# Last pairs of a scan kernel: single-number operations, a new order on ScalarE, and one scan's x in another buffer

### Which function is being tuned?

```python
def s5(x, ...):                       # once for each direction
    Lambda_bar = exp(Lam * Delta); B_bar = ((Lambda_bar - 1) / Lam)[:, None] * B_tilde
    Bu = x @ B_bar.T
    xs = associative_scan(h[t] = Lambda_bar * h[t-1] + Bu[t])
    return gelu(real(xs @ C_tilde.T) + D * x, approximate=False)

x = layernorm(x + s5_fwd(x) + flip(s5_bwd(flip(x))))
w = clip(round(weight / scale), -1, 1) * scale      # scale = max(mean(abs(weight)), 1e-5)
return layernorm(x + einsum('bsi,oi->bso', x, w))
```

### Which lines change?

Five things are changed. VectorE's `r_var` and `neg_mean` operations of the last pairs, on 128x2 elements, become two operations of 128x1 each. In steps 32 to 35 ScalarE does `high` of the next pair (the split of the sums, `s_hi`) after `gelu`, `seeds` and `states_high` and no longer before them. In step 31 `states_high` comes after `gelu` and `seeds`. The x of scan 29 (`OTHER`) is loaded into the visits' buffer `x_a`, which is no longer used by then, and scan 31's load waits for scan 27 and not for scan 29. ScalarE scales and splits the first pair (`scaled`, `high`) in step 9 ahead of its `states_high`, and no longer after step 9. GpSimd's and TensorE's lists keep their order.

```diff
--- before.py
+++ after.py
@@ -221,6 +221,7 @@
         setup_step, pool_step, scale_ready = sem("setup_step"), sem("pool_step"), sem("scale_ready")
 
         xa_loaded, xb_loaded = ([sem(f"{n}_loaded_{k}") for k in range(2)] for n in ("xa", "xb"))
+        xc_loaded = sem("xc_loaded")
         x_hi_ready, x_lo_ready, x_used = sem("x_hi_ready"), sem("x_lo_ready"), sem("x_used")
         u_done = sem("u_done")
         in_products, rotated = sem("in_products"), sem("rotated")
@@ -270,6 +271,18 @@
                 return q // 2 + 1 if q % 2 == 0 else None
             return (q + 1) // 2 if q % 2 and q + 1 < NV and (q + 1) // 2 > (LEAD - 1) // 2 + 1 else None
 
+
+        OTHER = NUMBER[TAIL[0]]
+
+        def xb_of(n):
+            return x_a[:, :, :] if n == OTHER else x_b[:, n % 2, :, :]
+
+        def xb_arrived(eng, n):
+            if n == OTHER:
+                eng.wait_ge(xc_loaded, 16)
+            else:
+                eng.wait_ge(xb_loaded[n % 2], 16 * (n // 2 + (n < OTHER or n % 2 != OTHER % 2)))
+
         block = ctx.enter_context(nc.Block())
 
         @block.sync
@@ -284,12 +297,20 @@
 
             def load_for_scan(n):
                 b, c, _ = SCANNED[n]
-                if n >= 2:
+                if n == OTHER:
+                    sp.wait_ge(x_lo_ready, 2 * NB * NK)
+                    sp.dma_start(xb_of(n), x_d[NK * b + c]).then_inc(xc_loaded, 16)
+                    return
+                if n == OTHER + 2:
+
+                    sp.wait_ge(seeded, HB * (n - 3))
+                    sp.wait_ge(added, 2 * (n - 3))
+                elif n >= 2:
 
                     sp.wait_ge(seeded, HB * (n - 1))
                     if opens(SCANNED[n - 2]):
                         sp.wait_ge(added, 2 * (n - 1))
-                sp.dma_start(x_b[:, n % 2, :, :], x_d[NK * b + c]).then_inc(xb_loaded[n % 2], 16)
+                sp.dma_start(xb_of(n), x_d[NK * b + c]).then_inc(xb_loaded[n % 2], 16)
 
             def store(pair):
                 f, half = divmod(pair, 2)
@@ -536,7 +557,7 @@
 
             def seeds(n, e):
                 d = SCANNED[n][2]
-                act.wait_ge(xb_loaded[n % 2], 16 * (n // 2 + 1))
+                xb_arrived(act, n)
                 if n == 0 and e == 0:
                     act.wait_ge(primed, 2)
                     act.wait_ge(out_weights_loaded, 32)
@@ -545,7 +566,7 @@
                     act.wait_ge(gelu_ready, 2 * n + e)
                 for k in range(2):
                     h = 2 * e + k
-                    nc.scalar.activation(py[:, k, :], x_b[:, n % 2, h, :], ACT.Identity,
+                    nc.scalar.activation(py[:, k, :], xb_of(n)[:, h, :], ACT.Identity,
                                          scale=d_sb[:, d, h:h + 1]).then_inc(seeded, 1)
 
             def gelu(n, e):
@@ -630,6 +651,9 @@
                 if splits(q):
                     x_high(splits(q), 0)
                     x_high(splits(q), 1)
+                if q == LEAD - 1:
+                    scaled(PAIRS[LEAD])
+                    high(PAIRS[LEAD])
                 if scan_of(q):
                     states_high(NUMBER[scan_of(q)])
                 if n is not None:
@@ -641,8 +665,6 @@
                     seeds(Y_OF[q + 1], 0)
                 if q == 1:
                     out_weights_high(B_)
-            scaled(PAIRS[LEAD])
-            high(PAIRS[LEAD])
             for q in range(LEAD, TAIL_AT + 1):
                 n = Y_OF[q]
                 if splits(q):
@@ -654,9 +676,12 @@
                     x_high(splits(q), 1)
                 scaled(PAIRS[q + 1])
                 high(PAIRS[q + 1])
-                states_high(n + 1)
+                if q < TAIL_AT:
+                    states_high(n + 1)
                 gelu(n, 1)
                 seeds(n + 1, 0)
+                if q == TAIL_AT:
+                    states_high(n + 1)
                 final(PAIRS[q])
             for q in range(TAIL_AT + 1, ALONE):
                 n = Y_OF[q]
@@ -665,11 +690,11 @@
                 if q > TAIL_AT + 1:
                     final(PAIRS[q - 1])
                 scaled(PAIRS[q + 1])
-                high(PAIRS[q + 1])
                 gelu(n, 1)
                 if scan_of(q):
                     seeds(n + 1, 0)
                     states_high(n + 1)
+                high(PAIRS[q + 1])
             scaled(PAIRS[ALONE + 1])
             for q in range(ALONE, END + 1):
                 if q < END:
@@ -793,7 +818,7 @@
                 total = g[:, G_SLOT[s[0:2]], h, :]
                 pool.wait_ge(gelu_ready, 2 * n + e + 1)
                 if opens(s):
-                    other = x_b[:, n % 2, h, :]
+                    other = xb_of(n)[:, h, :]
                 else:
                     pool.wait_ge(added, 2 * NUMBER[(s[0], s[1], 1 - s[2])] + e + 1)
                     other = g2[:, e, :, :]
@@ -1028,8 +1053,10 @@
                     op = V.bn_aggr(mv_r[:, k, :], stats_r[:, k, :])
                 op.then_inc(r_moments, 1)
                 dve.wait_ge(r_moments, late + 1)
-                V.tensor_scalar(r_var[:, pair % 2, :], mv_r[:, :, 1], EPS, eps_2[:, 0:1], ALU.mult, ALU.add)\
-                 .then_inc(r_term, 1)
+                for k in range(2):
+                    op = V.tensor_scalar(r_var[:, pair % 2, k:k + 1], mv_r[:, k, 1:2], EPS, eps_2[:, 0:1],
+                                         ALU.mult, ALU.add)
+                op.then_inc(r_term, 1)
 
             def tile_stats(pair, k):
                 dve.wait_ge(ff_done, 2 * pair + k + 1)
@@ -1044,10 +1071,11 @@
                 dve.wait_ge(r_term, pair - PAIRS[TAIL_AT])
 
                 dve.wait_ge(shift_ready, pair)
-                V.tensor_scalar(neg_mean[:, :], mv[:, :, 0], -1.0, None, ALU.mult)
-                V.tensor_scalar(var[:, 0:1], mv[:, 0, 1:2], r_var[:, pair % 2, 0:1], None, ALU.add)
-                V.tensor_scalar(var[:, 1:2], mv[:, 1, 1:2], r_var[:, pair % 2, 1:2], None, ALU.add)\
-                 .then_inc(var_ready, 1)
+                for k in range(2):
+                    V.tensor_scalar(neg_mean[:, k:k + 1], mv[:, k, 0:1], -1.0, None, ALU.mult)
+                for k in range(2):
+                    op = V.tensor_scalar(var[:, k:k + 1], mv[:, k, 1:2], r_var[:, pair % 2, k:k + 1], None, ALU.add)
+                op.then_inc(var_ready, 1)
 
             def final(pair, k):
                 tile = 2 * pair + k
```

### Where does the old version spend its time?

The page is one execution under the profiler, slowest core; times in us unless marked ns, Lnnn a source line. Parts: engine busy times, 40 slices in busy tenths (PEclk is TensorE's granted clock), DMA queues, the critical chain, the costliest instruction groups (busy, mean ns, idle before and its releaser), DMA issues.

```text
span 562.7 us, 7038 instructions
## 1 busy us (share of the span) xinstructions
PE 521.2 (93%) x2316; PEld 415.5 (74%) x2316; DVE 467.3 (83%) x665; ACT 398.2 (71%) x635; POOL 447.6 (80%) x262
## 2 busy tenths in 40 slices
PE   2899999969999999999999999999999998788995
PEld 1677877748887888777887888787888886566773
DVE  8979999994879777997879777998779769986696
ACT  4554544667879778877878778777878777477762
POOL 7795985986879878797879889797879867789763
PEclk9899999999999999999999999999999999899998
DMA  6624433422534433343433433243443240531233
GB/s 224 224 77 149 142 112 120 133 91 76 180 120 149 150 113 117 114 144 112 162 139 131 156 126 112 110 152 113 153 147 112 75 149 2 186 113 38 76 112 112
DMA packets 20099, 70.70 MB, mean 126 GB/s; under 512 B 2400, under 2 KB 3424, under 8 KB 15712
## 3 DMA queue, kind: packets, MB, share of 16 engines
q1 hardware_dynamic: 20064, 70.27, 35.8%
HBM read 53.48 MB, written 16.78 MB: 125 GB/s over the span
## 4 chain that ended last, share of the span: by engine, by line
PE 61%; DVE 19%; POOL 9%; ACT 6%; issue 4%; DMA 0%; POOLq 0%; ACTq 0%; DVEq 0%
PE py L383 8%; PE py L375 8%; PE py L377 8%; PE pu L355 7%; PE pu L350 7%; PE pu L345 7%; PE pf L421 6%; PE pf L416 6%; PE pf L403 3%; DVE pu L973 3%; POOL rstd L780 2%; POOL st_lo L773 2%; DVE r_var L1031 2%; ACT res L612 1%; ACT g L569 1%
## 5 line engine op out<-in xcount | busy, mean ns | idle before, releaser
L375 PE MATMUL py<-st_hi,ct_hi 128*128 128x512 f32 x256 | 105.5, 412 | 9.3 <-ACT st_hi L532 5.8
L377 PE MATMUL py<-st_hi,ct_lo 128*128 128x512 f32 x256 | 102.4, 400 | 0.0
L569 ACT ACTIVATE g<-py 128x1024 f32<-128x1024 f32 x64 | 65.2, 1018 | 49.5 <-PE py L383 49.5
L800 POOL TENSOR_TENSOR g<-g 128x1024 f32<-128x1024 f32 x32 | 80.6, 2523 | 24.3 <-ACT g L569 24.2
L800 POOL TENSOR_TENSOR g<-g,x_b 128x1024 f32<-128x1024 f32 x32 | 78.9, 2465 | 20.9 <-ACT g L569 20.9
L773 POOL TENSOR_TENSOR st_lo<-st,st_hi 128x1024 fp32r<-128x1024 f32 x32 | 79.5, 2485 | 13.7 <-ACT st_hi L532 13.7
L787 POOL TENSOR_TENSOR s_lo<-g,s_hi 128x1024 fp32r<-128x1024 f32 x32 | 77.5, 2421 | 15.2 <-ACT s_hi L587 15.2
L548 ACT ACTIVATE py<-x_b,d_sb 128x512 f32<-128x512 f32 x128 | 83.4, 683 | 6.7 <-DMA x_b<-x_dram 0.9
L945 DVE TENSOR_TENSOR prod<-pu,tab 128x1024 f32<-128x1024 f32 x32 | 39.2, 1224 | 58.9 <-PE pu L355 57.8
L350 PE MATMUL pu<-x_hi,bt_lo 128*128 128x512 f32 x256 | 80.8, 397 | 4.9 <-POOL bt_lo L751 2.5
L345 PE MATMUL pu<-x_hi,bt_hi 128*128 128x512 f32 x256 | 81.4, 400 | 1.0 <-ACT x_hi L526 0.7
(11 more groups left out here) (134 smaller groups left out, 1009.2 us busy)
## 6 DMA issues: line engine op xcount, KB each, us to landing
x_b<-x_dram SPq DMA_DIRECT2D x32, 1024.0 KB, 5.0
x_a<-x_dram SPq DMA_DIRECT2D x32, 512.0 KB, 3.7
out_dram<-res SPq DMA_DIRECT2D x64, 256.0 KB, 2.0
g<-bt_dram SPq DMA_DIRECT2D x2, 512.0 KB, 5.8
g<-ct_dram SPq DMA_DIRECT2D x1, 1024.0 KB, 8.8
g<-wt_dram SPq DMA_DIRECT2D x1, 1024.0 KB, 8.5
par<-par_dram SPq DMA_DIRECT2D x1, 3.0 KB, 1.6
d_sb<-d_dram SPq DMA_DIRECT2D x1, 4.0 KB, 9.3
```

The source lines that it names most:

```text
L375: nc.tensor.matmul(py[:, k, :], ct_hi[:, 2 * d + c, P * h:P * h + P], st_hi[:, c, :], start=False, stop=False, skip_group_check=True)
L377: nc.tensor.matmul(py[:, k, :], ct_lo[:, 2 * d + c, P * h:P * h + P], st_hi[:, c, :], start=False, stop=False, skip_group_check=True)
L800: nc.gpsimd.tensor_tensor(total, total, other, ALU.add).then_inc(added, 1)
```

### What were the times without the change?

| what | before |
|---|---|
| median of 3 runs (lowest, highest) | 565.34 us (565.03, 565.85) |
| the profiled execution | 564.48 us |
| its span in the profile | 562.7 us |
| TensorE matmul busy | 521.2 us (93%) |
| VectorE busy | 467.3 us (83%) |
| GpSimd busy | 447.6 us (80%) |
| ScalarE busy | 398.2 us (71%) |
| chain that ended last: TensorE, VectorE, GpSimd, ScalarE | 61%, 19%, 9%, 6% |

### What did the forecast say?

TensorE was taken as the bound through steps 10 to 31, VectorE in the last six pairs. Terms -2.4 - 2.0 + 4.9 + 0.9 = +1.4 us gave 566.7 us, between 563.6 and 569.2 us.

### What happened to the run time?

Slower: a run takes 1.2% more time than it did.

The changed kernel takes 572.91 us (median of 4 runs, 571.49 to 573.03) against 565.6 us before (565.03 to 566.99). The ratio is 1.0121, with a 95% interval from 1.0105 to 1.0137: 7.3 us slower, where +1.4 us was forecast. The profiled execution took 573.03 us, its span in the profile 571.2 us.

A forecast was written before the change was run, and what follows sets the result against it.

The forecast's parts named there:

- the first pair: Steps 10 to 31, TensorE the bound: scaling and splitting moved ahead gains 2.4 us that should last, at most 2.7 us.
- the price of that order: Steps 33 and 34: s_hi behind st_hi delays s_lo, then st_lo comes 2.4 us later; 4.9 us lost over both steps.
- step 32: VectorE was late here and now loses one held r_var, so the new ScalarE order costs perhaps 0.9 us.
- the end of the held r_var: VectorE, last six pairs: single numbers should be spared r_var's 1.95 us; only about 0.5 us a pair comes back.
- the six pairs at the end: VectorE sets the 5.25 us period; TensorE needs some 4.7 us a pair, so 2 us gained over the stage.
- the strongest case for the other side: End stage gives back about 4.5 us of r_var waits, step 32 gains 1.8 us: 561.5 us; chance of faster 0.24.
- the moved x: The moved load of x ended no wait on the chain; no gain or cost counted.

### Why the prediction had the direction right and the size wrong

**The main cause.** The change makes ScalarE split the next pair's sums (s_hi) after the states (st_hi), but leaves GpSimd's list as it was, with the sums' remainder s_lo ahead of the states' remainder st_lo. So st_lo, which the next GELU hangs on, has to wait for s_hi and for s_lo. With only ScalarE's old order put back the kernel took 557.6 us, 15.3 us less than the changed one's 572.9 us; with the new order kept, but st_lo ahead of s_lo on GpSimd, it took 559.8 us. The kernel before took 565.6 us. Some of the 15.3 us is a set-up that took longer in the changed kernel's trace; from scan 28's GELU to the end the two traces differ by 14.5 us.

**The step that failed: the price of that order.** The prediction named this mechanism and gave it 2.4 us in each of steps 33 and 34 and, less what a freed r_var gains there, 0.9 us in step 32, 5.8 us in all. Measured in the same way, against the kernel before, the three intervals between the starts of the GELUs of scans 28 to 31, which are these steps, grew by 2.2, 5.3 and 3.6 us, 11.0 us in all. The order by itself put 14.0 us there: the intervals are 17.4, 18.1 and 16.5 us, and with the old order put back alone 12.3, 12.9 and 12.9 us. Of the prediction's step one part was right: s_lo now stands in front of st_lo and delays it by its own length, 2.33 us in the middle interval (from scan 29's GELU to scan 30's). One part was wrong: the prediction let both splits on ScalarE be done when the last one was done before, and they are done 1.2 us later. Two more things followed, which a sum of shifted durations does not hold. For the middle interval, 5.27 us longer than with the old order:

| part | us | from |
|---|---|---|
| s_lo stands between the last split and st_lo | 2.3 | st_lo starts at 506.28, s_lo at 503.95 |
| st_lo itself, against the scan | 0.9 | 3.25 us for 2.38 |
| TensorE's four st_lo products at the lower pace | 0.9 | 2.07 us for 1.20 |
| both splits done later, counted from the GELU's start | 1.2 | 502.84 + 1.04 - 493.61 = 10.27 us for 9.06, of which 0.99 us is a wait for TensorE |

**The clock.** The longer wait for st_lo, 4.6 us in place of 0.3 us, left TensorE without work, and it came back at 1.88 us from one group of four products to the next in place of 0.93. This is its lower level, 1.2 GHz in place of 2.4: the granted clock was 0.50 to 0.51 in the 4.6 us behind the wait. Over three groups the pace recovered, and behind them the next GELU had to wait 0.99 us. The prediction priced a wait of TensorE as time only, and it also set the pace of the work behind it.

**The scan.** The prediction booked the end of the held r_var only as a gain. On two numbers r_var ended when GpSimd's operation ended, and so, in the kernel before, the scan behind it began when GpSimd had finished st_lo and took 2.5 us. On single numbers (0.34 us for two) the scan starts sooner, and with s_lo and st_lo back to back on GpSimd both suffer: in step 33 the scan took 6.05 us in place of 2.48 and st_lo 3.25 us in place of 2.38. With r_var put back on two numbers under the new order, st_lo took 2.34 us again and the scan 4.62 us, but the kernel 574.7 us, and the three intervals together came to 51.6 us for 52.0. So this is a small addition to the cost and not its root. The Trainium skill says, in "SBUF — State Buffer", section "Who interferes with whom", that a VectorE instruction with two inputs in SBUF contends with a GpSimd instruction that reads SBUF, over a port pair that is an exclusive lock. The trace agrees: the two scans took 2.84 and 3.30 us, where alone the two take 2.48 us together; the first ended 1.1 us after s_lo, the second 1.1 us after st_lo, and the scans that read PSUM in step 31 took 2.46 us for both beside a GpSimd addition.

**Step 32.** The prediction let the freed r_var of this step offset most of the cost and came to 0.9 us. Under the old order that gain is real: the single numbers take the first interval from 14.5 to 12.3 us. Under the new order they take it from 18.7 to 17.4 us, but the order itself costs 5.1 us here, 17.4 us for 12.3.

**What held.** For the six pairs at the end the prediction counted 2.0 us of gain, because TensorE needs some 4.7 us a pair: measured, the period went from 5.25 to 4.61 us and the stretch behind the last GELU start shrank by 1.9 us. TensorE was busy in all of the 4.61 us, so its work per pair is the floor, and the strongest case for the other side, an end stage that gives back 4.5 us, did not come. For the first pair it counted 2.4 us, capped by s_lo, and expected them to last: with the order and r_var put back, in two traces whose set-up took the same time, the kernel is 2.5 us ahead right behind the first pair and still 2.5 us ahead at scan 28. The prediction also said that the moved x ended no wait on the chain; in those two traces neither it nor step 31's order shows in the GELU starts, which keep the lead of 2.5 us and add only 0.7 us, in step 32 (next paragraph).

**What stays open.** With the order and r_var both put back the kernel takes 561.4 us, 4.8 us less than the kernel before beside it. The traces show 2.5 us of that from the first pair and 0.7 us in step 32, where TensorE, after the same wait of 3.03 us, ran at its lower level in the kernel before (0.63 us a product) and not in the other (0.40 us); what decided this is not shown. The other 1.6 us is no more than what the traced execution of the kernel before, 564.5 us, differs from the median of the later runs, 566.2 us; no trace shows where it lies. The set-up alone differs between traces: TensorE's product of the weights' absolute sums began at 35.4 us in the kernel before and at 37.7 us in the changed one, with the same work ahead of it. So some 2 us of the measured 7.3 us may be the set-up's and not the change's. The first pair's scaling, step 31's order, the moved x and neg_mean in single numbers were not run apart.

### What carries over to other kernels?

When one engine's order is changed, walk through the list of every engine that takes its results: a split that moves back on ScalarE drags along whatever stands behind its consumer in GpSimd's queue. Change both lists together, or neither; here one swap on GpSimd brought back 13 of 15 us, and leaving both lists alone was 2 us better still (557.6 us for 559.8). And a stall is not always waste: before removing one, ask what begins sooner and against whom it will run, and whether a longer wait on TensorE will also lower its pace.

### What did the runs show of the hardware that I had not expected?

- A VectorE operation on 128x2 numbers in SBUF (r_var) took between 0.88 and 2.24 us beside GpSimd's subtractions and additions and ended with GpSimd's operation; two on 128x1 took 0.34 us together in the same places. Splitting an operation in two made it more than five times as fast in the worst case.
- GpSimd is held too: its 128x2 power operation (rstd) took 1.61 us in place of 0.70 when the scans of VectorE ended beside it, and its subtraction of 128x1024 took 3.25 to 3.30 us in place of 2.4.
- A wait does not settle TensorE's level by its length alone: after 3.03 us without work in step 32 it came back at the lower level in the kernel before (0.63 us a product) and at the upper one with the order and r_var put back (0.40 us).
- The same set-up differed by up to 2.3 us between traces. In the four in which TensorE ran at its lower level between 22 and 30 us, the product of the weights' absolute sums began at 35.4 to 35.8 us; in the two in which it did so between 30 and 38 us, after a wait of 2.3 to 2.6 us, at 37.4 and 37.7 us.
